# Wavelet fields in 64x64 tiles, sparser loads of the scans' lines, and the last two sums on VectorE

**Profile.** One profiled execution on the slowest core, in us unless ns is written; L12 is line 12 of the kernel. 1 busy time (PEld: TensorE's weight loads), 2 busy tenths in 40 slices (PEclk: granted clock), 3 DMA queues, 4 the chain that ended last, 5 costly groups with the idle time before them and its releaser, 6 DMA issues.

```text
span 651.8 us, 18908 instructions; the slowest of 8 cores (640.8 to 651.8 us)
## 1 busy us (share of the span) xinstructions
PE 559.1 (86%) x7498; PEld 295.9 (45%) x7498; DVE 559.2 (86%) x1089; ACT 416.5 (64%) x795; POOL 290.4 (45%) x409
## 2 busy tenths in 40 slices
PE   1799988779977777999999989697899898988894
PEld 0277755544443555545454544353433333433342
DVE  3689995766787458999999999599999999999992
ACT  0477853544665356555555555253798989888896
POOL 0001012000002002544444444243799999999997
PEclk9799997999997999999999999799899999999998
DMA  8999961119923391566666665743355555655563
GB/s 235 261 296 281 330 241 66 69 41 310 331 77 85 83 194 44 154 167 160 174 160 184 171 167 152 193 119 106 112 182 179 179 183 175 187 173 185 173 191 116
DMA packets 97560, 112.19 MB, mean 172 GB/s; under 512 B 8896, under 2 KB 76224, under 8 KB 97344
## 3 DMA queue, kind: packets, MB, share of 16 engines
q1 hardware_dynamic: 97472, 110.99, 59.1%
HBM read 71.50 MB, written 38.54 MB: 169 GB/s over the span
## 4 chain that ended last, share of the span: by engine, by line
PE 26%; ACT 17%; issue 6%; SPq 6%; DMA 3%; DVE 2%; POOL 0%; ACTq 0%; POOLq 0%; DVEq 0%
PE ps L1825 16%; ACT modes L1889 7%; ACT s_cu L1875 6%; PE ps L1811 4%; PE ps L1817 3%; SPq L1627 3%; ACT tab L1889 2%; PE ps L1791 2%; SPq L205 2%; PE ps L1799 2%; DMA s_part<-modes 1%; SPq L1625 1%; DVE s_ncx L1713 1%; ACT modes L1887 1%; DMA s_part<-tab 1%
## 5 line engine op out<-in xcount | busy, mean ns | idle before, releaser
L1759 POOL TENSOR_TENSOR s_u<-low,images 128x256 f32<-128x256 f32 x224 | 163.6, 730 | 102.5 <-DVE low L1701 97.0
L1713 DVE TENSOR_TENSOR_SCAN s_ncx<-ps,images 128x512 f32<-128x512 f32 x112 | 135.8, 1213 | 0.1
L1723 DVE TENSOR_TENSOR_SCAN s_dx<-ps,s_ncx 128x255 f32<-128x255 f32 x192 | 120.7, 668 | 0.1
L1701 DVE SCALAR_TENSOR_TENSOR low<-s_u,ps 128x256 f32<-128x256 f32 x253 | 99.6, 394 | 12.7 <-PE ps L1791 8.6
L1875 ACT ACTIVATE s_cu<-s_u 128x512 f32<-128x512 f32 x127 | 80.1, 631 | 37.2 <-POOL s_u L1759 35.5
L1825 PE MATMUL ps<-s_cu,conv_w 64*64 64x256 f32 x1024 | 83.7, 397 | 19.1 <-ACT s_cu L1875 19.1
L1825 PE MATMUL ps<-s_ncx,conv_w 64*64 64x256 f32 x1024 | 79.8, 382 | 8.6 <-ACT tab L1885 4.3
L1765 POOL TENSOR_TENSOR modes<-modes,images 128x256 f32<-128x256 f32 x84 | 61.5, 732 | 3.7 <-ACT modes L1901 1.5
L1825 PE MATMUL ps<-s_dx,conv_w 64*64 64x256 f32 x768 | 59.7, 381 | 0.0
L1825 PEld LDWEIGHTS ps<-s_cu,conv_w 64*64 64x64 f32 x1024 | 30.2, 133 | 62.2 <-ACT s_cu L1875 57.7
L1885 ACT COPY modes<-ps 128x512 f32<-128x512 f32 x48 | 28.2, 587 | 38.2 <-PE ps L1825 20.4
(11 more groups left out here) (250 smaller groups left out, 1058.2 us busy)
## 6 DMA issues: line engine op xcount, KB each, us to landing
images<-in_x SPq DMA_DIRECT2D x16, 1024.0 KB, 14.1
images<-s_part SPq DMA_DIRECT2D x61, 256.0 KB, 2.9
out<-modes SPq DMA_DIRECT2D x48, 256.0 KB, 2.1
images<-in_L_real SPq DMA_DIRECT2D x16, 512.0 KB, 12.4
images<-in_L_imag SPq DMA_DIRECT2D x16, 512.0 KB, 15.7
images<-in_x SPq DMA_DIRECT2D x28, 256.0 KB, 4.3
s_part<-modes SPq DMA_DIRECT2D x46, 128.0 KB, 3.2
s_part<-modes SPq DMA_DIRECT2D x92, 64.0 KB, 3.0
```

The lines of the kernel that those rows point to most:

```text
L1701: op = nc.vector.scalar_tensor_tensor(carry[at % 2][:, :], prev, 0.0, g, ALU.max, ALU.mult)
L1713: nc.vector.tensor_tensor_scan(line(m, ncx[i][:].rearrange("p r w -> p (r w)")), line(m, pg.ps[:, H_GATES[m % 2]]), line(m, xs[tile_of(m)] ...
L1723: op = nc.vector.tensor_tensor_scan(line(m, dx[i][:, r, 1:W]), line(m, pg.ps[:, H_GATES[m % 2], r * W:(r + 1) * W][:, body]), line(m, ncx[ ...
L1759: op = nc.gpsimd.tensor_tensor(u[i][:, r, :], carry[at % 2][:, :], x, ALU.subtract)
```

**Old kernel.**

| what | value |
|---|---|
| median of 3 runs | 651.3 us |
| the profiled execution, its slowest core's span | 653.8 us, 651.8 us |
| PE, DVE, ACT, POOL busy | 559.1, 559.2, 416.5, 290.4 us |
| PE and DVE busy in 290 to 360 us | 70.00 and 70.00 us |
| the same in 360 to 420 us | 51.88 and 52.88 us |
| PE busy in 30 to 80 us; in 150 to 165 us | 50.00 us; 14.10 us |
| granted clock in 15 to 30 us | 0.77 |
| one issue on the SyncE queue for a group of lines | 0.62 to 0.64 us |
| landing of a 256 KB piece of lines, median | 4.3 us |
| last early group issued by; scans start at | 239.2 us; 249.95 us |

**Computes.**

```python
x = x + spectral(gn(x))          # rfft2, 32x32 modes, channel mix, irfft2
x = x + wavelet_pyramid(gn(x))   # 3 levels: the corner becomes a low-pass of half size
x = x + spectral(gn(x))
x = x + scans(gn(x))             # four directions, then a 1x1 convolution and relu

def step(prev, xs):              # one direction, along H or W
    xr, wr = xs
    new = jnp.maximum(wr * prev + xr, 0.0)
    return (new, new)
```

**Patch.** Five things are changed.

- The fields of the corner stage are computed in 64x64 tiles only. The table has 96 more columns, with zeros and a copy, so that the smallest field can be summed in a 64-row tile.
- Four groups of lines, not three, are loaded in the mix stage ahead of the scans. The others come in two halves per five steps, not one per two.
- VectorE adds the mean and subtracts the tile for the last two tiles, in one operation; ScalarE and GpSimd did it.
- In the forward stage the first unit's turn and pyramid come ahead of the second unit's rows, the table for them is fetched half a unit earlier, and two matmuls without use precede the first rows. One more stands in the corner stage. The last unit's lines on VectorE let the corner of the unit before in between.
- One buffer of the scans lies in a used part of the table.

```diff
@@ table
+NHC = NCR + Q3 + 2 * Q3
+    hc = [n * np.concatenate([c, -s], 1).T @ a.T for n, a in zip(signs, pyramid)]
+    none = np.zeros((2 * M, Q3))
+    put("HC", np.tile(np.concatenate(hc + [none, none, hc[2][:, Q3:]], 1), (2, 1)))
@@ class Lines
-    EARLY = 3
+    EARLY = 4
@@ forward: SyncE
-                    if u == 1:
-                        sp.dma_start(pg.tab[:, first:second], ...).then_inc(pg.down_in, 16)
+                        if (u, hb) == (1, 0):
+                            sp.dma_start(pg.tab[:, first:second], ...).then_inc(pg.down_in, 16)
@@ forward: TensorE
+                pg.keep_busy(2, (0, COL["ID"][1]))
                 for u in range(NU):
+                    if u == 1:
+                        fw.pe_turn(pe, 0)
+                        pyramid(0)
                     ...
                     fw.pe_rows(pe, u, lambda hb: R[:, u, hb])
-                    if u > 0:
+                    if u > 1:
                         fw.pe_turn(pe, u - 1)
-                    if u > 1:
                         fw.pe_unit_modes(pe, u - 2)
-                    if u > 0:
                         pyramid(u - 1)
@@ corner: fields(u)
-                    for regions in ((lower, upper), (left,), (least,)):
-                        for of_field in range(2):
-                            for e in range(2):
-                                for at, cols, first in regions:
-                                    ...
+                    def region(e, at, cols, weights, of, start, stop):
+                        src = vu[rows[e], :, of:of + cols.stop - cols.start]
+                        return nc.tensor.matmul(bank[e][at, :, cols], hc[rows[e], weights:weights + 64], src,
+                                                start=start, stop=stop)
+                    for e in range(2):
+                        region(e, lower, slice(0, Q1), AT1 + 64, AT1, True, False)
+                        region(e, upper, slice(Q2, Q1), AT1, AT1 + Q2, True, False)
+                    for e in range(2):
+                        region(e, lower, slice(0, Q1), 64, 0, False, True)
+                        region(e, upper, slice(Q2, Q1), 0, Q2, False, True)
+                    for e in range(2):
+                        region(e, upper, slice(Q3, Q2), AT2, AT2 + Q3, True, False)
+                    for e in range(2):
+                        region(e, upper, slice(Q3, Q2), 0, Q3, False, True)
+                    for e in range(2):
+                        region(e, upper, slice(0, Q3), NCR + Q3, AT2, True, False)
+                    for e in range(2):
+                        region(e, upper, slice(0, Q3), AT3, AT3, False, False)
+                    for e in range(2):
+                        mm = region(e, upper, slice(0, Q3), 0, 0, False, True)
@@ scans: SyncE, load_half(m)
-                    g, r = m // XG + lines.EARLY, m % XG // RF
-                    if m % RF == 0 and g < NT // XG:
+                    if m % 5 not in (0, 2):
+                        return
+                    half = 2 * (m // 5) + (m % 5 == 2)
+                    g, r = half // RF + lines.EARLY, half % RF
+                    if g < NT // XG:
@@ scans: VectorE, at the end
+                for m in range(STEPS - LAST, STEPS):
+                    dve.wait_ge(z_done, m + 1)
+                    zi = z[m % NZ].rearrange("p r w -> p (r w)")
+                    nc.vector.scalar_tensor_tensor(zi, zi, sts[:, 0:1], xs[tile_of(m)].rearrange("p r w -> p (r w)"),
+                                                   ALU.add, ALU.subtract).then_inc(last_summed, 1)
@@ scans: GpSimd and ScalarE
-                for m in range(STEPS - 2, STEPS):
-                    for r in range(RF):
-                        sums(m, r)
-                    if m > NT:
+                    if NT < m <= STEPS - LAST:
                         raise_mean(m - 1)
-                raise_mean(STEPS - 1)
```

More of the change, by code:

```diff
@@ L36 @@
 NCR = sum(CORNER)
+NHC = NCR + Q3 + 2 * Q3
 KST = 6
 _widths = [("FH", HB * 2 * M), ("FR", HB * 2 * M), ("FI", HB * 2 * M), ("ID", P), ("D1", HB * 128), ("D2", HB * 64),
-           ("D2L", HB * 64), ("D3", HB * 64), ("EW", RF * W), ("EH", 2 * H), ("GM", P), ("EC", NCR), ("HC", NCR)]
+           ("D2L", HB * 64), ("D3", HB * 64), ("EW", RF * W), ("EH", 2 * H), ("GM", P), ("EC", NCR), ("HC", NHC)]
 COL = {}
@@ L94, in constant_table @@
     signs = (-1, 1, 1, 1)
-    put("HC", np.tile(np.concatenate([n * np.concatenate([c, -s], 1).T @ a.T for n, a in zip(signs, pyramid)], 1), (2, 1)))
+    hc = [n * np.concatenate([c, -s], 1).T @ a.T for n, a in zip(signs, pyramid)]
+    none = np.zeros((2 * M, Q3))
+    put("HC", np.tile(np.concatenate(hc + [none, none, hc[2][:, Q3:]], 1), (2, 1)))
     put("D1", rows(lines(a1.T) / 4))
@@ L129, in allocate_mixers, with keep_busy @@
         self.alpha_in, self.minus_done = self.sem("alpha_in", True), self.sem("minus_done", True)
-    def keep_busy(self, n):
+    def keep_busy(self, n, cols=None):
+        lo, hi = cols or COL["EH"]
         for _ in range(n):
-            self.nc.tensor.matmul(self.ps[:, 6], self.t("ID"), self.t("EH"), start=True, stop=True)
+            self.nc.tensor.matmul(self.ps[:, 6], self.t("ID"), self.tab[:, lo:hi], start=True, stop=True)
     @staticmethod
@@ L472, in _ @@
                             sp.dma_start(pg.tab[:, 0:first], consts[:, 0:first]).then_inc(pg.tab_in, 16)
-                    if u == 1:
-                        sp.dma_start(pg.tab[:, first:second], consts[:, first:second]).then_inc(pg.down_in, 16)
+                        if (u, hb) == (1, 0):
+                            sp.dma_start(pg.tab[:, first:second], consts[:, first:second]).then_inc(pg.down_in, 16)
                 sp.dma_start(pg.tab[:, second:], consts[:, second:]).then_inc(pg.consts_in, 16)
@@ L576, in half_size, with lines_of @@
                                                           ALU.mult, ALU.add)
-                def lines_of(u):
+                def lines_of(u, between=None):
                     xr = R[:, u].rearrange("p n c w -> p (n c) w")
@@ L597, in lines_of @@
                     dve.wait_ge(f2_done, u + 1)
+                    if between:
+                        between(u - 1)
                     pg.wait(dve, down_done, 2 * u)
@@ L617, in _ @@
                         dve.wait_ge(loaded[u % RING], landed(u))
-                    lines_of(u)
-                    if u > 0:
+                    if u == NU - 1:
+                        lines_of(u, less_corner)
+                    else:
+                        lines_of(u)
+                    if 0 < u < NU - 1:
                         less_corner(u - 1)
@@ new lines, in fields @@
+                    lower, upper = slice(64, P), slice(0, 64)
+                    for e in range(2):
[6 more added lines that the diff above has]
+                        region(e, upper, slice(Q3, Q2), AT2, AT2 + Q3, True, False)
@@ L1289, in _ @@
                 columns(0)
+                pg.keep_busy(1)
                 fields(0)
@@ L1573, in phase_scans @@
         ncx = [sb(f"ncx{i}", [P, RF, W]) for i in range(NS)]
-        dx = [sb(f"dx{i}", [P, RF, W + 2]) for i in range(NS - 1)]
-        at = COL["EC"][0]
-        dx.append(pg.tab[:, at:at + RF * (W + 2)].rearrange("p (r w) -> p r w", r=RF))
+        dx = [sb(f"dx{i}", [P, RF, W + 2]) for i in range(NS - 2)]
+        for name in ("D1", "EC"):
+            at = COL[name][0]
+            dx.append(pg.tab[:, at:at + RF * (W + 2)].rearrange("p (r w) -> p r w", r=RF))
         flat_low = low[:].rearrange("p b j r m -> p (b j r m)")
@@ L1595, in phase_scans @@
         clamped, mixed, z_done = pg.sem("s_clamped"), pg.sem("s_mixed"), pg.sem("s_z_done")
-        raised, summed = pg.sem("s_raised"), pg.sem("s_summed")
+        raised, summed, last_summed = pg.sem("s_raised"), pg.sem("s_summed"), pg.sem("s_last_summed")
         turned, gates_turned = pg.sem("s_turned"), pg.sem("s_gates_turned")
@@ L1599, in phase_scans @@
         part_in = [pg.sem(f"s_part_in{i}") for i in range(NPT)]
-        KEPT = 3
+        KEPT, LAST = 3, 2
         def dx_of(i, phase):
@@ L1629, in store_out @@
                 def store_out(m):
-                    sp.wait_ge(summed, 2 * (m - NT + 1))
+                    if m < STEPS - LAST:
+                        sp.wait_ge(summed, 2 * (m - NT + 1))
+                    else:
+                        sp.wait_ge(last_summed, m - (STEPS - LAST) + 1)
                     sp.dma_start(rows_of(out, tile_of(m)), z[m % NZ].rearrange("p r w -> p (r w)")
```

**Outcome.** Slower: a run takes 1.5% more time than it did.

The kernel after takes 662.8 us (median of 6 runs, 660.57 to 663.47), the kernel before 651.6 us beside it. The ratio is 1.0152, 95% interval 1.0109 to 1.0196: slower, and outside the range of 641 to 658 us.

What follows compares the result with a forecast made beforehand. It took TensorE and VectorE as both full in the scans, at 2.92 us a step, with 10 us lost through the SyncE queue. Sum: 651.3 + 3 - 2 - 1.6 - 1.5 = 649.2, said as 649 us, range 641 to 658.

Steps and rivals of the forecast that it cites:

- the scans lose 3 us: Scans: 10 us expected back from the SyncE queue, 13 us added by waits for late lines; net plus 3 us.
- the waits: Scans: TensorE waits for the last three groups of lines, 1 to 2, 5 to 6 and 7 to 8 us; plus 13.
- the 10 us of the full queue: First half of the scans: 10 us lost behind SyncE's nine transfers per two steps, expected back with 21 per five.
- the fourth early group: Ahead of the scans: its 3.9 us of issues fit ahead of the line matmuls that end that stage at 250.
- The small gains: Outside the scans: start minus 2 us, corner fields minus 1.6, tail minus 1.5.
- The end: Tail: raising of 0.72 us and two GpSimd sums of 1.41 together become one VectorE pass of about 0.7; minus 1.5.
- The fields: Corner: new tiles save a twelfth by columns, about 0.2 us for each of eight units; minus 1.6 us.
- The start: Forward stage: the first pyramid moves into TensorE's 4.62 us gap before the second unit's rows; minus 2 us.
- the start, corner and mixes: Ahead of the scans: start minus 2 us, corner fields minus 1.6 us.
- The prediction's own way to a slower kernel, 659 us: Queue returns half its 10 us, late lines cost 16, start gives nothing: 659 us; slower by over 1% had chance 0.18.

**Why the prediction was wrong.**

The forecast was 649 us, about no change, from a sum in which the scans lose 3 us. They lost 12, and the total rose by 11.

**Main cause: lines that come too late.** Groups of lines are loaded every five steps but used every four, so each is nearer to its use than the one before; the last half is issued in the step that needs it. TensorE waited 18.5 us for four groups (0.9, 4.7, 5.7 and 7.2), and three of the waits were each followed by a step at half clock, 6.5 us more. In medians of single cores at undisturbed clock on one chip, the kernel before took 644.0 us, the kernel after with only the schedule of loads put back 636.8, and the kernel before with only that schedule changed 662.9. One more group loaded early, at the same pace, takes the scans from 413 to 393 us.

**Right mechanism, wrong size: the waits.** The prediction named this wait, and the last two groups at 7 to 8 and 5 to 6 us, which the trace confirms (7.2 and 5.7). It put the group before at 1 to 2 us; it was 4.7. The SyncE queue had waited for only 1.2 us in the 20 us from 378, so the half of step 47 began only at 394.1 us, 3.8 us after the mix of step 46 was done, and its last piece was issued at 396 and landed in 4.8 us. The group before that, for which it had nothing, waited 0.9.

**Missed: the clock after a wait.** This is the largest step that failed. Each long wait was priced as idle time alone. The profile of the kernel before held the price already: behind its own wait of 4.3 us, for a copy by ScalarE into a buffer whose store had just landed, a mix took 2.84 us and not 1.37. The chain of waits, then the timeline of TensorE, with a short wait for comparison:

```profile
350.46 1.37 PE ps L1825 x24
...
417.31 2.84 PE ps L1825 x24
```

```profile
409.93 0.66 PE L1825 MATMUL ps<-s_ncx,conv_w 64*64 64x256 f32 x8 [0.84 <-ACT modes L1885]
...
417.31 1.13 PE L1825 MATMUL ps<-s_ncx,conv_w 64*64 64x256 f32 x8 [4.29 <-ACT tab L1885]
```

After the change three waits of 4.7 us and more each led into a step of 4.3 to 4.6 us where 2.3 are usual, with a granted clock of 0.50; the wait of 0.9 us did not. The Trainium skill, "TensorE: Matmul & The Clock Gate", section "HAM oscillation — how this bites in real kernels", tells of a kernel in which waits for a DMA send TensorE back to its lower clock again and again; this trace agrees, at 2.0 to 2.2 us each.

**Partly right: the 10 us of the full queue.** The prediction expected back 10 us that the steps before lost behind a SyncE queue that issued for 5.7 of 5.8 us. Ten was the slowest core's loss: from the first mix to that of step 63 the eight cores of the kernel before took 188.4 to 194.6 us, median 193.0. With the lines in time (five groups early, the sparser pace) it is 184.9 us, so the 8 us of the median core came back whole; over all of the scans it is 401.4, less 1.4 for the shorter tail, against 393.0, so 7 us. Little of it had been lost by step 43 (median 127.7 us, 125.8 after the change). Most was lost between the mixes of steps 50 and 55, behind the six gate transfers of step 48: 20.1 us in the kernel before, 14.6 to 15.3 with the lines in time, though these transfers are still there. So the loss comes where they fall on a full queue. In the kernel after, the lines were late in just these steps, and nothing of the return was left at their end (median 205.8 us at step 63). The Trainium skill, "Perfetto Trace Analysis", section "What "DMA-bound" means", lists an issuing engine whose track is solid with transfers as a limit of its own; the trace agrees, as in the kernel before the queue waited for only 5.2 of the 130 us from 290 to 420 while the DMA share was 0.65 to 0.66.

**Missed: the fourth early group is not free.** The prediction held that its 3.9 us of issues fit ahead of the line matmuls. From the first early load to the start of the scans it took 23.2 us with three groups in every profile on undisturbed cores, and 27.0 with four, 29.0 and 30.0 with five. The issues do fit: the line matmuls begin 14.1 us after the first early load in both kernels. But TensorE pauses in the middle of them for 1.8 to 3.9 us, with nothing that the views name as what it waits for. In the kernel before (timeline of TensorE):

```profile
240.88 7.49 PE L930 MATMUL ps<-tab,m_xbd 64*64 64x128 f32 x256 [1.04 <-ACT m_xbd L995]
```

In the kernel after, the same matmuls come in two pieces:

```profile
232.06 6.19 PE L942 MATMUL ps<-tab,m_xbd 64*64 64x128 f32 x202 [1.04 <-ACT m_xbd L1007]
...
241.70 3.26 PE L942 MATMUL ps<-tab,m_xbd 64*64 64x128 f32 x54 [3.45 <-issue]
```

The second piece ran here at a granted clock of 0.51 and took 3.26 us; on a core whose clock had not fallen it took 1.83. All 40 profiled cores with four or five early groups have this pause, and none of the 24 with three, so the early groups bring it. On every core it falls behind the same matmul, the 202nd, or the 240th where only the loads of the kernel before were changed: a place in the program and not a moment. The traces also have the packets of the DMA queue that carries instructions. On all 40 cores TensorE goes on 1.3 to 1.7 us after a packet of 16 KB of that queue has ended, which had started 5.1 to 8.4 us into the line matmuls; with three groups such a packet starts 2.3 to 3.7 us into them, and there is no pause. So a wait for instructions, held up behind the loads of lines, fits all 64 cores, but no run moved these packets by themselves, and the cause is not shown.

**The small gains were too small.** The end was right: 1.5 us predicted, 1.4 measured. The fields save 0.33 us per unit and not 0.2, though they have more matmuls. The prediction took their columns to fall by a twelfth; counted from the diff over all matmuls of a unit they fall from 4608 to 4352, one eighteenth, and in the upper half of the array by a tenth, while the time fell by 13%, so the columns alone do not account for it. The start saved 3.3 us by the last unit's rows, not 2: the second unit's rows ran at full clock and not at half. At the first early load the kernel was 6.8 us ahead of before, where 3.6 were predicted. How the change's parts share the rest of that was not separated.

Sum of the terms, measured and predicted: the start, corner and mixes -6.8 (-3.6), the fourth group +3.8 (0), the scans without their tail +13.4 (+3), the tail -1.4 (-1.5). This makes +9 for the median core; the slowest core, which sets the time, gives 11. The prediction's own way to a slower kernel, 659 us, had 16 us for late lines and half of the queue's 10 us returned; the lines cost 25 on the slowest core.

**What to carry to other kernels.**

When loads are spaced out to relieve an issue queue, compare their period with the period of use: at five steps against four, the head start shrinks by a step with each group, and the end of the loop has to be checked, not its mean rate. A head start of one more group was worth 20 us in the scans here. Price a long wait of TensorE as the idle time plus the step at half clock behind it, with a row of such a step from the same trace. And before a loss is ascribed to a stage, read it on all cores: the 10 us of the slowest core were 8 on the median one.

**What the runs showed of the hardware.**

In the scans of the kernel after, on its eight cores, each of the 15 waits for lines of 4.7 to 8.0 us led into matmuls at half speed (eight of them in 1.13 us and not 0.66), and none of the four waits of 0.9 to 2.2 us did. In between both came: of two waits of 4.33 us on two cores, one did and one did not.

TensorE paused for 1.8 to 3.9 us within one run of line matmuls when four or five groups of lines were loaded ahead of the scans, and not with three; it went on 1.3 to 1.7 us after a packet of the instruction queue ended. The DMA engines were full in that stretch: the store of 0.8 KB of statistics behind the loads took 6.2 us to land before and 8.1 us after.
